# Spreading the places of a batch one slot later, and zeros multiplied before the first rows

## What was changed

VectorE runs `place_entries` of a batch in the slot of its `top`, a slot earlier than before, at the slot's end: its first five instructions alone, and the rest in turns with `resid`. `publish` moves to the front part of its slot. TensorE runs `spread` right behind the scores, then `turn_xn2` and `places`, and readout, logits and `turn_xn` last. ScalarE's order is changed to fit. The plan's chains run in slot TOTALS_AT, a slot earlier. Ahead of the first rows of the second stage TensorE waits for the last table write of its ring and multiplies eight blocks of zeros.

```diff
-            for n in range(-3, B + 5):
+            for n in range(-3, B + 4):
...
-            phase1(pool, lambda s: batches(s, (4, enter)))
+            phase1(pool, lambda s: batches(s, (3, enter)))
...
                 Chain.start_again(dve)
-                if s.n == TOTALS_AT + 1:
-                    dve.wait_ge(plan_ps, 1)
-                    turns(place_entries(s - 4), replaceable(), ranks(), remap())
-                else:
-                    taking_turns(s, (4, place_entries), (3, top), (-1, norm_and_scale), (2, renormed_x))
+                taking_turns(s, (2, renormed_x), (3, top), (-1, norm_and_scale))
+                taking_turns(s, (4, publish))
                 taking_turns(s, (0, score))
                 if s.n == 0:
                     constants()
-                taking_turns(s, (1, resid))
-                taking_turns(s, (4, publish))
+                if s.n == TOTALS_AT:
+                    dve.wait_ge(plan_ps, 1)
+                    turns(place_entries(s - 3), replaceable(), ranks(), remap())
+                    return
+                going = []
+                batches(s, (3, lambda b: going.append(place_entries(b))))
+                for chain in going:
+                    for _ in range(AHEAD):
+                        next(chain)
+                batches(s, (1, lambda b: going.append(resid(b))))
+                turns(*going)
...
-            phase1(act, lambda s: batches(s, (1, copy_pT), (-1, rough(rough_a, c_norm, NORM, rstd_a)), (2, norm_x1),
-                                          (3, exps), (-1, norm_x), (2, copy_xn2T), (0, exp_scores), (-1, copy_xnT),
+            phase1(act, lambda s: batches(s, (1, copy_pT), (2, norm_x1), (-1, rough(rough_a, c_norm, NORM, rstd_a)), (3, exps),
+                                          (2, copy_xn2T), (-1, norm_x), (0, exp_scores), (-1, copy_xnT),
                                           (1, rough(rough_c, c_resid, RESID, rstd_c))))
...
-                batches(s, (1, turn_probs), (0, scores), (1, readout), (2, turn_xn2), (-1, turn_xn), (2, logits), (3, places))
+                batches(s, (1, turn_probs), (0, scores), (4, spread), (2, turn_xn2), (3, places))
                 if s.n == TOTALS_AT:
                     totals()
-                batches(s, (4, spread))
+                batches(s, (1, readout), (2, logits), (-1, turn_xn))
...
+            pe.wait_ge(tabled[(B - 1) % 4], B // 4 * ENTERS * 16)
+            for i in range(WARM):
+                pe.matmul(bank[0][:, 0:256], zeros[:, 0:P], zeros[:, 0:256], start=True, stop=True)
             turn_rows(Unit(0), (0, 1, 2))
...
+WARM = 8
 TOTALS_AT = B + 2
+AHEAD = 5
```

## The program it belongs to

```python
x = x + readout(layernorm(x), ctx, mask)            # softmax(x @ ctx.T / sqrt(512)) @ ctx
h = layernorm(x)
probs = softmax(h @ gate_weight.T)                  # 64 experts
top_val, top_idx = lax.top_k(probs, 8)              # weights divided by their sum
# experts 5 to 8 of a token that nobody chose first are rerouted to a similar chosen one
order = argsort(rerouted.reshape(-1))
y = (silu(gate) * up) @ down                        # per expert, on its tokens
out = zeros.at[tok].add(y * w)                      # scattered back
return x + out
```

## Where the time went without the edit

| | |
|---|---|
| median of 3 runs | 843.57 us (843.35 to 845.75) |
| profiled execution, its own time | 845.52 us |
| its span in the trace | 843.8 us |
| TensorE busy | 691.8 us (82%) |
| VectorE busy | 556.3 us (66%) |
| ScalarE busy | 455.3 us (54%) |
| GpSimd busy | 518.0 us (61%) |
| mean granted TensorE clock | 0.913 |

### Its profile

One profiled execution on the slowest core, in us unless ns is written; L12 is line 12 of the kernel. 1 busy time (PEld: TensorE's weight loads), 2 busy tenths in 40 slices (PEclk: granted clock), 3 DMA queues, 4 the chain that ended last, 5 costly groups with the idle time before them and its releaser, 6 DMA issues. The chain is left out here.

```text
span 843.8 us, 15268 instructions
## 1 busy us (share of the span) xinstructions
PE 691.8 (82%) x4278; PEld 566.6 (67%) x4278; DVE 556.3 (66%) x1308; ACT 455.3 (54%) x885; POOL 518.0 (61%) x461
## 2 busy tenths in 40 slices
PE   5998988943049999999899999998988999999740
PEld 2555555522038999988798888887877888787630
DVE  5687788765226767766677777767777676776720
ACT  3544444320026766666776767676766667666620
POOL 6046666666453888787686666666666666666440
PEclk9998799865559999999999999999999999999965
DMA  8997796530365999999999999999999999999557
GB/s 295 389 355 246 220 319 188 179 122 6 115 194 149 219 239 239 235 238 244 227 249 249 258 263 262 241 250 245 256 254 226 248 235 243 235 241 238 126 109 162
DMA packets 107557, 189.93 MB, mean 225 GB/s; under 512 B 33521, under 2 KB 35441, under 8 KB 106065
## 3 DMA queue, kind: packets, MB, share of 16 engines
q1 hardware_dynamic: 74274, 125.61, 48.6%
q0 software_dynamic: 33200, 63.35, 36.4%
HBM read 143.40 MB, written 56.24 MB: 237 GB/s over the span
## 5 line engine op out<-in xcount | busy, mean ns | idle before, releaser
L1224 PE MATMUL bank<-xh,w1h 128*128 128x256 f32 (+7 forms) x768 | 228.7, 298 | 18.0 <-DVE h L896 10.8
L1226 PE MATMUL bank<-xh,w1l 128*128 128x256 f32 (+7 forms) x768 | 220.4, 287 | 0.0
L1225 PE MATMUL bank<-xl,w1h 128*128 128x256 f32 (+7 forms) x768 | 220.3, 287 | 0.0
L610 POOL DMA_INDIRECT xg<-normed_tokens,list x145 | 158.4, 1092 | 64.0 <-issue 48.8
L594 POOL DMA_INDIRECT list_table<-token,slot x112 | 113.5, 1014 | 94.8 <-DVE token L765 64.9
L1224 PEld LDWEIGHTS bank<-xh,w1h 128*128 128x128 f32 x768 | 147.3, 192 | 22.9 <-issue 22.4
L619 POOL DMA_INDIRECT out_rows<-ys,list x73 | 116.3, 1593 | 69.7 <-ACT ys L1041 52.8
L619 POOL DMA_INDIRECT second_sum<-ys,list x70 | 113.3, 1618 | 68.5 <-ACT ys L1041 44.8
L1225 PEld LDWEIGHTS bank<-xl,w1h 128*128 128x128 f32 x768 | 147.6, 192 | 0.0
L913 DVE TENSOR_TENSOR xl<-bank,xh 128x448 fp32r<-128x448 f32 (+3 forms) x145 | 84.3, 617 | 95.8 <-ACT xh L1048 71.3
L1226 PEld LDWEIGHTS bank<-xh,w1l 128*128 128x128 f32 x768 | 147.4, 192 | 0.0
(11 more groups left out here) (210 smaller groups left out, 1125.9 us busy)
## 6 DMA issues: line engine op xcount, KB each, us to landing
raw<-in_w SPq DMA_DIRECT2D x195, 256.0 KB
raw<-in_w2a SPq DMA_DIRECT2D x65, 256.0 KB
ctxT_s<-in_ctxT SPq DMA_DIRECT2D x16, 768.0 KB
ctx_s<-in_ctx SPq DMA_DIRECT2D x16, 768.0 KB
raw<-in_w2b SPq DMA_DIRECT2D x65, 128.0 KB
list_table<-blank SPq DMA_DIRECT2D x30, 256.0 KB
x_in<-in_x SPq DMA_DIRECT2D x16, 224.0 KB
out_rows<-x SPq DMA_DIRECT2D x16, 224.0 KB
```

Of the source, the lines that this page charges most:

```text
L610: pool.indirect_dma_start(xg[u.on(XGS)][0:u.m, t, :], None, normed, bass.IndirectOffsetOnAxis(ap=lists[u.on(LISTS)][0:u.m, t, 0:1], axis=0 ...
L1224: pe.matmul(bank[m][:, 0:W], wh, mh, start=(c == 0), stop=False)
L1225: pe.matmul(bank[m][:, 0:W], wh, ml, start=False, stop=False)
L1226: mm = pe.matmul(bank[m][:, 0:W], wl, mh, start=False, stop=(c == DK - 1))
```

## Timing with the edit

The edit hardly moved the run time (+0.42%).

| | before | changed |
|---|---|---|
| median of 30 runs | 844.45 us (841.99 to 847.77) | 848.39 us (841.06 to 853.7) |
| ratio | | 1.0042, 95% interval 1.0023 to 1.0061 |
| profiled execution | 845.52 us | 850.54 us |
| its span | 843.8 us | 848.8 us |
| mean granted TensorE clock | 0.913 | 0.927 |

The change made the kernel slower by 4 us, well under 1%. The changed kernel also varies more: its runs spread over 12.6 us, those of the kernel before over 5.8.

The account below looks back on a forecast made before the run. It took the order of waits, with no engine full, to pace the first stage and TensorE to bound the second. 843.6 less 12 (slots), 2 (first slot write) and 1.5 (zeros) gave 828 us, range 814 to 840.

Parts of the forecast that it names:

- VectorE waits about 2 us per slot for the spread: First stage, L763: VectorE waits 1.80 and 2.19 us for a spread TensorE runs only after the same slot's logits and places.
- GpSimd needs 8.9 us per batch, so it is not the limit: First stage: GpSimd's seven table writes at 1.27 us take 8.9 us per batch, so it isn't the limit until the tail.
- Slots of 10.5 to 10.6 us, 12 us gained: First stage: slots shrink from 11.5 to 10.5 to 10.6 us, which over some 13 slots gives 12 us.
- its term for TensorE: First stage: per slot TensorE's work is 11.5 us less some 2 us of gaps.
- The first slot write 2 us earlier, 2 us gained: Start of the first stage: the first slot write comes about 2 us earlier in its own slot.
- the forecast's strongest way to a loss: First stage: VectorE's chain of entries delays residual, rough root and next slot by 0.3 us; 16 slots make 848 us; slower 0.07.
- The list loads follow the last table write, and both move with the stage: End of first stage: GpSimd's writes run to 223.16 us, list loads follow at 233.48, and both move with the stage.
- The zeros, multiplied ahead of the first rows to raise TensorE's clock, give 1.5 us: Before the second stage's first rows: zeros raise TensorE's clock, granted 0.50 from 240 to 252 us, worth 1.5 us.

## Review

### Why the prediction was wrong

**Main cause.** GpSimd's table writes pace the first stage, before and after: a slot, the step in which each engine handles one batch's part, took 11.26 us in both. With four of the seven writes per batch it fell to 9.22 us in the old order and to 10.47 us in the new one. So a shorter chain on the other engines could not show in the middle of the stage, and the new chain isn't shorter but 1.25 us longer. Whether it is the issue of the writes on GpSimd or their landing that paces is not shown.

**The loss.** The 4 us lost (0.42%, 0.23 to 0.61% in the runs) are less well explained. In the profiled execution 4.1 us had been lost by the third slot. There the new order, at 10.5 us per slot, published a batch while GpSimd was still writing the one before, GpSimd wrote fourteen times without a pause, and VectorE and ScalarE took TensorE's results late. The slot took 17.36 us instead of 11.07, and GpSimd stood idle 8.52 us of it. When GpSimd was kept quiet ahead of that batch, the signals came at once, and the stall moved to the next pair of batches written without a pause (21.28 us). That unbroken writes cause the hold is supported by this, by the slots of the kernel before and by a hold of 7.98 us behind its last writes; how they hold it is open, and some signals amid such writes are not held.

The long slot is not the whole account. The second stage started 5.2 us late. It starts when SyncE has issued its weight loads, and these wait for the plan, which came 8.1 us late: it was 4.5 us late when VectorE's slow steps began, and lost 3.6 us more in them, as each took 0.7 us instead of some 0.2. SyncE's shorter issue of the weights gave 3 us back. Why the steps were slow is not known. And one execution in which GpSimd did pause between the first two batches, so that no slot took 17 us, loaded its lists only 0.75 us later than the kernel before, yet took 845.04 us against a median of 841.7.

Point by point:

- *VectorE waits about 2 us per slot for the spread (TensorE's matmuls that spread a batch's list places over 128 rows), because TensorE runs it late in the slot.* This step failed. The wait was real, its reason was not: it ended 1.13 to 1.57 us after GpSimd's seventh issue, whether the spread had ended 0.4 or 4.3 us earlier. With four writes per batch, and the spread still behind the logits, the slot fell to 9.22 us and the wait was all but gone.
- *GpSimd needs 8.9 us per batch, so it is not the limit.* This is the step that decided the forecast. The sum counted only its issue time and left out what lies between two bursts: the 1.1 to 1.6 us until the signals are taken, VectorE's three writes and the start. With those the loop is 10.6 to 11.6 us, all of the slot. The 2.0 to 2.7 us that GpSimd idled per slot were part of its own loop and not slack.
- *Slots of 10.5 to 10.6 us, 12 us gained.* The new order does need 10.47 us when GpSimd has four writes to do, so the size was close, though its term for TensorE was not (the last point). But it was compared with 11.5 us as if that were the old order's need; that is 9.22 us. Nothing was gained: 11.26 us in both.
- *The first slot write 2 us earlier, 2 us gained.* It came 0.7 us earlier and the second 2.2 us. That lead is what let the second batch catch up with GpSimd, and it was lost in the next slot.
- *VectorE's chain that works out the list places, run ahead of the residual, delays it by 0.3 us per slot, which makes 848 us.* This was the forecast's strongest way to a loss. The number came close by luck, the reason was wrong: the slots did not grow, and with the head start of that chain taken away they went up to 12.2 us and the kernel took 1.0051 of the time before.
- *The list loads follow the last table write, and both move with the stage.* They moved, by 5.2 and 4.1 us, but the lists follow SyncE's weight loads, and these the plan. The last table write had ended 10.3 us ahead of the lists before the change and 11.4 us behind it.
- *The zeros, multiplied ahead of the first rows to raise TensorE's clock, give 1.5 us.* They gave nothing that can be seen: the changed kernel took 1.0042 of the time before with them and 1.0040 without. They ended at 238.32 us, TensorE stood idle for 6.80 us, and the first rows were turned at 0.50 of full speed.
- *TensorE's work is the slot's 11.5 us less some 2 us of gaps.* The row beside it, 37.30 of 40 us busy, leaves 2.7 us in 40, or 0.8 per slot. But the share itself misled. With four writes TensorE did the work of 4.3 slots in 36.52 of 40 us at a granted clock of 1.00, where it had been granted 0.87. The Trainium skill, "Trainium Kernel Development and Optimization", section "Performance Expectations", calls matmul busy time a bad metric of how close a kernel is to its limit, since matmuls are pipelined; this case agrees, with the same matmuls in a slot of 9.22 instead of 11.26 us at nearly the same busy share.

The sum of 828 us was 20 us off, of which the 12 us of the slots are the largest part. The range, 814 to 840 us, had no room for the case that nothing is gained per slot.

### What to carry to other kernels

Where several engines turn in one loop, look for the wait whose end keeps a fixed distance from another engine's event in every slot, and not for the releaser that the program names: here the distance to GpSimd's last issue stayed within 1.13 to 1.57 us and the one to the spread ran from 0.4 to 4.3. An engine idle for a fifth of a slot can still pace it, if the idle time is the way back to its own next start. Take a suspected pace-setter's work down first (four writes instead of seven), then compare orders. Before counting on a stage's last transfer, see what its first load really stands behind: here it was other loads on the same engine. Zeros that ended 6.80 us ahead of the real work brought nothing; no run had them end closer to it.

### What the runs showed of the hardware that was not expected

- Most indirect table writes take GpSimd 0.97 us, and 0.30 us to the next, with 64 B for each of up to 128 rows. The Trainium skill, "DMA: Bandwidth & Descriptors", section "SWDGE vs HWDGE vs iDMA", says that for transfers issued from GpSimd a core there computes the descriptors in software; the 0.97 us of GpSimd per write agree with work done there, though no run here varied the rows per write.
- While GpSimd wrote seven times in a row, VectorE and ScalarE took results that TensorE's rows had as ended only 1.13 to 1.57 us after the last issue, both within 0.05 us. With fourteen in a row, waits of 9.99 and 12.62 us appeared, and with 21 in a row in the kernel before one signal was taken 7.98 us late while others were taken at once. TensorE's ends are modelled, so the rows do not tell a late signal from late work.
- Near the end of the first stage of the changed kernel each link of VectorE's chain of the plan took 0.7 us instead of some 0.2, from 211.5 to 227.7 us, nearly all of that while GpSimd wrote; the kernel before ran the same part up to 213.8 us at its usual pace, and GpSimd wrote there too. The stretch from the fifteenth to the sixteenth slot write, which holds the first of these links, took 11.15 us in the changed kernel and 11.12 without the head start, but 7.68 without the zeros and 7.69 in the kernel before. What sets it off stays open, as does the wide spread of the changed kernel's runs.
